# The first back phase of a four-layer network, as a two-stage software pipeline over unrolled chunks

### What is the reference?

```python
# _ss2d, after the scan; D = 192 channels, L = 64*64 positions
y = out_y[:, 0] + inv_y[:, 0] + unT(out_y[:, 1]) + unT(inv_y[:, 1])
y = y.reshape(Bb, D, H, W).transpose(0, 2, 3, 1)
mu = y.mean(-1, keepdims=True)
var = y.var(-1, keepdims=True)
y = (y - mu) / jnp.sqrt(var + 1e-05) * ln_g + ln_b
y = y * jax.nn.silu(z.transpose(0, 2, 3, 1))
out = jnp.einsum('bhwd,cd->bhwc', y, out_proj_w)
# _forward of layer 0
out = relu6(_conv(x1 + x2 + x3, fc2_w, 0) * bn2_s + bn2_b)   # x3 = _ss2d(...), fc2 is 1x1
# and around it: x = x + out
```

### What does the change do?

The back phase of layer 0 gets a function of its own, `back_first`, in which the 16 chunks are unrolled; the back phase of layer 1 stays with `back_phase`. The tiles `row`, `xc`, `acc`, `gate`, `s12` and `res` exist twice, and loads are issued one or two chunks ahead. Within the turn of chunk q, VectorE centres chunk q, adds `s12` to the projection of chunk q-1, forms the direction sums of chunk q+1, scales chunk q, adds the residual of chunk q-1, and multiplies chunk q by its gate; TensorE and ScalarE are ordered alike. Stores go out from GpSimd's queue.

```diff
--- before.py
+++ after.py
@@ -1486,6 +1486,237 @@
+def back_first(nc, tag, W, dram):
+    L = W * W
+    NCH = L // CH
+    NQ = B * NCH
+    with ExitStack() as ctx:
...
+        col = [sb(f"col{i}", [C, 2, L]) for i in range(2)]
+        row = [sb(f"row{i}", [C, 2, CH]) for i in range(2)]
+        xc = [sb(f"xc{i}", [C, 2, CH]) for i in range(2)]
+        acc = [sb(f"acc{i}", [C, 2, CH]) for i in range(2)]
+        gate = [sb(f"gate{i}", [C, 2, CH]) for i in range(2)]
+        s12 = [sb(f"s12{i}", [C, CH]) for i in range(2)]
+        res = [sb(f"res{i}", [C, CH]) for i in range(2)]
...
+        gated = [sb(f"gated{u}", [C, 2, MM]) for u in range(2)]
+        summed = [sb(f"summed{u}", [C, MM]) for u in range(2)]
+        bnr = [sb(f"bnr{u}", [C, MM]) for u in range(2)]
+        ps = ctx.enter_context(nc.psum_tensor(f"{tag}_ps", [P, 8, MM], F32))
...
+        cn = [ChannelNorm(sb, sem, 2, mean[:, :], ps[0:C, 2 * u, :], ps[0:C, 2 * u + 1, :], EPS, f"cn{u}") for u in range(2)]
+        def cols(q):
+            return slice((q % NCH) * CH, (q % NCH + 1) * CH)
+        with nc.Block() as block:
+            @block.sync
+            def _(sp):
+                for dst, src in [(dsk[:, :, :], dram["dskip"]), (mean[:, :], dram["mean2"]), (lng[:, :, :], dram["lng"]),
+                                 (wout[:, :, :], dram["wout"]), (fc2[:, :], dram["fc2"]), (bn2[:, :], dram["bn2"])]:
+                    sp.dma_start(dst, src).then_inc(w_loaded, 16)
+                def load_col(b):
+                    sp.dma_start(col[b % 2][:, :, :], dram["y"][b * 4 + 4].rearrange("(h p) n -> p h n", h=2)).then_inc(col_loaded[b % 2], 16)
+                def load_rows(q):
+                    b = q // NCH
+                    sp.dma_start(row[q % 2][:, :, :], dram["y"][b * 4 + 2, :, cols(q)].rearrange("(h p) n -> p h n", h=2)).then_inc(row_loaded[q % 2], 16)
+                    sp.dma_start(xc[q % 2][:, :, :], dram["xc"][b * 2, :, cols(q)].rearrange("(h p) n -> p h n", h=2)).then_inc(row_loaded[q % 2], 16)
+                def load_gate(q):
+                    b = q // NCH
+                    sp.dma_start(gate[q % 2][:, :, :], dram["gate"][b * D:(b + 1) * D, cols(q)].rearrange("(h p) n -> p h n", h=2)).then_inc(gate_loaded[q % 2], 16)
+                def load_s12(q):
+                    b = q // NCH
+                    sp.dma_start(s12[q % 2][:, :], dram["s12"][b * C:(b + 1) * C, cols(q)]).then_inc(s12_loaded[q % 2], 16)
+                def load_res(q):
+                    b = q // NCH
+                    sp.dma_start(res[q % 2][:, :], dram["x"][b * C:(b + 1) * C, cols(q)]).then_inc(res_loaded[q % 2], 16)
+                load_rows(0)
+                load_col(0)
+                load_rows(1)
+                load_gate(0)
+                load_s12(0)
+                load_res(0)
+                load_gate(1)
+                load_col(1)
+                for q in range(NQ):
+                    if q + 2 < NQ:
+                        sp.wait_ge(acc_step, 4 * q + 4)
+                        load_rows(q + 2)
+                    if q % NCH == NCH - 1 and q // NCH + 2 < B:
+                        load_col(q // NCH + 2)
+                    if q + 1 < NQ:
+                        if q > 0:
+                            for u in range(2):
+                                sp.wait_ge(sum_done[u], q)
+                            load_s12(q + 1)
+                            sp.wait_ge(out_sent[(q - 1) % 2], 16 * ((q - 1) // 2 + 1))
+                            load_res(q + 1)
+                        else:
+                            load_s12(1)
+                            load_res(1)
+                    if q + 2 < NQ:
+                        for u in range(2):
+                            sp.wait_ge(gate_done[u], 2 * q + 2)
+                        load_gate(q + 2)
+                for i in range(2):
+                    sp.wait_ge(out_sent[i], 16 * (NQ // 2))
+            @block.gpsimd
+            def _(pool):
+                for q in range(NQ):
+                    b = q // NCH
+                    pool.wait_ge(chunk_out, 2 * q + 2)
+                    pool.dma_start(dram["out"][b * C:(b + 1) * C, cols(q)], res[q % 2][:, :]).then_inc(out_sent[q % 2], 16)
+            @block.tensor
+            def _(pe):
+                def mean_sum(q):
+                    pe.wait_ge(acc_step, 4 * q + 4)
+                    for u in range(2):
+                        cn[u].tensor_mean(pe, [acc[q % 2][:, h, u * MM:(u + 1) * MM] for h in range(2)])
+                def project(q):
+                    for u in range(2):
+                        for h in range(2):
+                            pe.wait_ge(gate_done[u], 2 * q + h + 1)
+                            last = pe.matmul(ps[0:C, 4 + u, :], wout[:, h, :], gated[u][:, h, :], start=(h == 0), stop=(h == 1))
+                        last.then_inc(projected[u], 1)
+                def fc(q):
+                    for u in range(2):
+                        pe.wait_ge(sum_done[u], q + 1)
+                        pe.matmul(ps[0:C, 6 + u, :], fc2[:, :], summed[u][:, :], start=True, stop=True).then_inc(fc_done[u], 1)
+                pe.wait_ge(w_loaded, 16 * 6)
+                mean_sum(0)
+                for q in range(NQ):
+                    if q > 0:
+                        fc(q - 1)
+                    for u in range(2):
+                        cn[u].tensor_var(pe, q)
+                    if q + 1 < NQ:
+                        mean_sum(q + 1)
+                    project(q)
+                fc(NQ - 1)
+            @block.scalar
+            def _(act):
+                act.preload_act_table_set("natural_log_exp_and_others")
+                act.wait_ge(w_loaded, 16 * 6)
+                def relu(q):
+                    for u in range(2):
+                        act.wait_ge(fc_done[u], q + 1)
+                        act.activation(bnr[u][:, :], ps[0:C, 6 + u, :], ACT.Relu, bias=bn2[:, 1:2], scale=bn2[:, 0:1]).then_inc(bn_done[u], 1)
+                for q in range(NQ):
+                    for u in range(2):
+                        cn[u].scalar_square(act, q)
+                    if q > 0:
+                        relu(q - 1)
+                    for u in range(2):
+                        cn[u].scalar_rstd(act, q)
+                    for u in range(2):
+                        for h in range(2):
+                            cn[u].ready(act, q, h)
+                            act.activation(gated[u][:, h, :], cn[u].cen[:, h, :], ACT.Identity,
+                                           bias=lng[:, h, 1:2], scale=lng[:, h, 0:1]).then_inc(affine[u], 1)
+                relu(NQ - 1)
+            @block.vector
+            def _(dve):
+                dve.wait_ge(w_loaded, 16 * 6)
+                dve.tensor_tensor(dsum[:, :, 0:2], dsk[:, :, 0:2], dsk[:, :, 2:4], ALU.add).then_inc(d_sum, 1)
+                dve.wait_ge(d_sum, 1)
+                dve.tensor_tensor(dsum[:, :, 2:3], dsum[:, :, 0:1], dsum[:, :, 1:2], ALU.add).then_inc(d_sum, 1)
+                dve.wait_ge(d_sum, 2)
+                def direction_sum(q):
+                    b, p = q // NCH, q % 2
+                    if q % NCH == 0:
+                        dve.wait_ge(col_loaded[b % 2], 16 * (b // 2 + 1))
+                    dve.wait_ge(row_loaded[p], 32 * (q // 2 + 1))
+                    for h in range(2):
+                        dve.tensor_tensor(square(acc[p][:, h, :], W), square(row[p][:, h, :], W),
+                                          order_view(col[b % 2][:, h, :], 1, (q % NCH) * (CH // W), CH // W, W), ALU.add).then_inc(acc_step, 1)
+                    for h in range(2):
+                        dve.wait_ge(acc_step, 4 * q + 1 + h)
+                        dve.scalar_tensor_tensor(out=acc[p][:, h, :], in0=xc[p][:, h, :], scalar=dsum[:, h, 2:3], in1=acc[p][:, h, :],
+                                                 op0=ALU.mult, op1=ALU.add).then_inc(acc_step, 1)
+                def add_shortcut(q):
+                    dve.wait_ge(s12_loaded[q % 2], 16 * (q // 2 + 1))
+                    for u in range(2):
+                        dve.wait_ge(projected[u], q + 1)
+                        dve.tensor_tensor(summed[u][:, :], ps[0:C, 4 + u, :], s12[q % 2][:, u * MM:(u + 1) * MM], ALU.add).then_inc(sum_done[u], 1)
+                def add_residual(q):
+                    p = q % 2
+                    dve.wait_ge(res_loaded[p], 16 * (q // 2 + 1))
+                    for u in range(2):
+                        dve.wait_ge(bn_done[u], q + 1)
+                        dve.scalar_tensor_tensor(out=res[p][:, u * MM:(u + 1) * MM], in0=bnr[u][:, :], scalar=6.0,
+                                                 in1=res[p][:, u * MM:(u + 1) * MM], op0=ALU.min, op1=ALU.add).then_inc(chunk_out, 1)
+                direction_sum(0)
+                for q in range(NQ):
+                    for u in range(2):
+                        cn[u].vector_centre(dve, q, [acc[q % 2][:, h, u * MM:(u + 1) * MM] for h in range(2)])
```

(57 more changed lines are left out.)

### What did one profiled run look like?

The page is one execution under the profiler, slowest core; times in us unless marked ns, Lnnn a source line. Parts: engine busy times, 40 slices in busy tenths (PEclk is TensorE's granted clock), DMA queues, the critical chain, the costliest instruction groups (busy, mean ns, idle before and its releaser), DMA issues. The chain is left out here.

```text
span 9653.1 us, 121305 instructions
## 1 busy us (share of the span) xinstructions
PE 7564.1 (78%) x32268; PEld 3413.4 (35%) x32268; DVE 7952.5 (82%) x6373; ACT 6141.2 (64%) x10208; POOL 6033.1 (62%) x3246
## 2 busy tenths in 40 slices
PE   8996688788887888888888866589678887777777
PEld 2332344344443444444344432133234443222322
DVE  8896699999999999999999965576479998886555
ACT  2222788888888888888888863211288988112545
POOL 2222799999999999999999960000189999000000
PEclk9998899999999999999999987699889999887777
DMA  1323466565556656556556665301246666210000
GB/s 50 87 66 88 104 156 152 137 159 146 147 147 151 151 138 162 140 140 159 145 146 150 154 165 144 100 24 35 59 123 149 151 153 154 64 46 18 14 15 18
DMA packets 389630, 1087.46 MB, mean 113 GB/s; under 512 B 92696, under 2 KB 95412, under 8 KB 384514
## 3 DMA queue, kind: packets, MB, share of 16 engines
q1 hardware_dynamic: 379652, 1019.76, 42.4%
q0 software_dynamic: 6880, 52.35, 2.1%
q10 hardware_dynamic: 2688, 11.02, 0.4%
HBM read 857.33 MB, written 225.53 MB: 112 GB/s over the span
## 5 line engine op out<-in xcount | busy, mean ns | idle before, releaser
L617 POOL TENSOR_TENSOR scan_hc<-scan_h,scan_crep 128x1024 f32<-128x1024 f32 x1920 | 4513.0, 2374 | 81.7 <-PE scan_ps_y L313 65.2
L562 DVE TENSOR_TENSOR_SCAN scan_h<-scan_dA,scan_carry,scan_ps_b 128x1024 f32<-128x1024 f32 x1536 | 3535.9, 2336 | 341.4 <-PE scan_ps_b L305 94.6
L419 ACT ACTIVATE scan_dA<-scan_drep,scan_rates 128x1024 f32<-128x1024 f32 x1928 | 2206.6, 1145 | 728.6 <-DVE scan_h L562 719.8
L313 PE MATMUL scan_ps_y<-scan_hc,scan_sel 128*64 128x512 f32 x7712 | 2092.2, 621 | 2.5 <-POOL scan_hc L617 2.5
L460 ACT ACTIVATE scan_outer<-scan_duT,scan_bT 128x192 f32<-128x192 f32 x5168 | 1971.2, 442 | 0.1
L305 PE MATMUL scan_ps_b<-scan_ident,scan_duT 128*128 128x128 f32 x7696 | 1058.2, 281 | 764.3 <-DVE scan_h L562 764.3
L305 PEld LDWEIGHTS scan_ps_b<-scan_ident,scan_duT 128*128 128x128 f32 x7696 | 836.5, 142 | 1396.4 <-DVE scan_h L562 1350.2
L305 PE MATMUL scan_ps_b<-scan_ident,scan_outer 128*128 128x128 f32 x7696 | 1064.4, 282 | 242.7 <-DVE scan_h L562 145.4
L554 DVE TENSOR_TENSOR scan_ps_b<-scan_ps_b,scan_brep 128x1024 f32<-128x1024 f32 x960 | 1159.9, 1208 | 29.6 <-PE scan_ps_b L305 24.4
L305 PEld LDWEIGHTS scan_ps_b<-scan_ident,scan_outer 128*128 128x128 f32 x7696 | 835.1, 142 | 956.4 <-DVE scan_h L562 543.3
L562 DVE TENSOR_TENSOR_SCAN scan_h<-scan_dA,scan_ps_b 128x1024 f32<-128x1024 f32 x384 | 861.1, 2276 | 127.9 <-PE scan_ps_b L305 92.0
(11 more groups left out here) (210 smaller groups left out, 8319.4 us busy)
## 6 DMA issues: line engine op xcount, KB each, us to landing
scan_crep<-scratch_c SPq DMA_DIRECT2D x1296, 256.0 KB, 5.0
scan_brep<-scratch_b SPq DMA_DIRECT2D x648, 256.0 KB, 6.1
scan_drep<-scratch_delta SPq DMA_DIRECT2D x492, 256.0 KB, 8.5
scratch_y<-scan_ysb SPq DMA_DIRECT2D x164, 384.0 KB, 4.5
scan_xu<-scratch_xc SPq DMA_DIRECT2D x84, 512.0 KB, 7.3
scratch_delta<-scan_delta SPq DMA_DIRECT2D x84, 512.0 KB, 7.3
scan_yfwd<-scratch_y SPq DMA_DIRECT2D x80, 384.0 KB, 7.8
scan_xu<-scratch_xc SPq DMA_DIRECT2D x168, 128.0 KB, 8.8
```

The source lines that it names most:

```text
L313: last = pe.matmul(ps_y[k * QD:(k + 1) * QD, g, :], sel[:, :], hc[:, i % HRING, k * MM:(k + 1) * MM], start=(pair == 0), stop=(pair == 2 * ...
L419: act.activation(dA[:, i % ARING, :], drep[parity][g][:, :], ACT.Exp, scale=rates[parity][:, col:col + 1]).then_inc(exp_done, 1)
L562: dve.tensor_tensor_scan(h[:, i % HRING, step], dA[:, i % ARING, step], ps_b[:, i % 2, step], start, ALU.mult, ALU.add).then_inc(scan_done, 1)
L617: pool.tensor_tensor(hc[:, i % HRING, :], h[:, i % HRING, :], crep[slot][:, :], ALU.mult).then_inc(prod_done, 1)
```

### How fast was the old version?

| | before |
|---|---|
| median of 3 runs | 9671.5 us (9667.2 to 9677.83) |
| profiled execution, its time / its span | 9654.61 us / 9653.1 us |
| PE busy (TensorE matmul) | 7564.1 us (78%) |
| DVE busy (VectorE) | 7952.5 us (82%) |
| ACT busy (ScalarE) | 6141.2 us (64%) |
| POOL busy (GpSimd) | 6033.1 us (62%) |
| mean granted TensorE clock | 0.927 of full speed |
| memory traffic | 1087.46 MB, mean 113 GB/s |
| first back phase, first load of its data to last store issued | 5722.1 to 6213.6 us |

### Did it help?

Run time went down by 1.8%.

The changed kernel takes 9493.15 us in the median of 4 runs (9478.93 to 9502.19), the kernel before 9674.67 us (9667.2 to 9682.49): a ratio of 0.9818 with a 95% interval of 0.9806 to 0.9831, or 164 to 188 us saved. 9533 us was predicted, with 9502 as the lower end of the range.

What follows compares the result with a forecast made beforehand. The chain through one chunk was taken to bound the phase, with VectorE's work setting the pace after the change: 16 x 18 = 288, plus 16, plus 26, is 330 us for 468, 138 saved: 9533 us, range 9502 to 9575.

Steps and rivals of the forecast that it cites:

- the chain through one chunk: Back phase of layer 0: no engine or transfer full; 16 chunks pass one after another, 29.2 us each, 468 us in all.
- what a turn of VectorE costs: Each chunk in the changed phase: 18 us, from about 16.3 of VectorE work and some 1.7 of remaining waits.
- leftover waits: VectorE in each chunk: of 13.6 us idle, some 1.7 us remain once the neighbouring chunk's sums fill the gaps.
- filling and draining the pipeline: Start and end of the 16 chunks: 16 us added once to 16 x 18 us.
- The work: VectorE's busy time in the phase: about 16.3 us a chunk, from 260.0 us over 16 chunks.
- Late loads: Row loads queued behind 3 MB column loads, each 14 us of transfer: 26 us for the three after the first.
- the gaps by their sum: VectorE's idle in one chunk: mean 5.7, deviation 2.1, projection 4.5, ReLU 1.3, together 13.6 us, filled by the neighbouring chunk's sums.
- a mixture of both speeds: TensorE's 28 matmuls a chunk: between 24 us at the mean's rate and 12.6 at the variance's, just below VectorE.
- second floor of 311 us: Transfers of the phase: 70.2 MB at 226 GB/s take 311 us from 5722, ending at 6033, close to VectorE's end.
- The rival: In-order queues lock both chunks together: 29.2 us chain plus about 1.3 a chunk, giving 9692 us; chance of slower 0.03.

### Why was the prediction right in direction and too small?

**Main cause.** The changed phase, counted from its first weight load to the next phase's, went from 498.2 to 326.7 us because two chunks are in flight: VectorE fills its waits for one with work on the other, and TensorE, idle less, runs at its higher clock for longer (mean granted clock 0.90 against 0.74). VectorE's waits inside the phase fell from 205.2 to 42.2 us. With the serial order alone put back, and double tiles, early loads, unrolling and the separate store queue kept, the phase took 497.0 us and the kernel 1.0001 of the time before. With the order kept and the load tiles single again, the phase took 337.9 us; with the stores back on ScalarE's queue, 325.5 us.

**What bounds the phase before: right.** The prediction said that no engine and no queue was full and that the chain through one chunk, 29.2 us, set the pace. Earlier loads without the new order changed nothing, which shows it.

**The term that failed: what a turn of VectorE costs.** The prediction took 18 us a chunk, 16.3 of work and 1.7 of leftover waits, and 16 us on top for filling and draining the pipeline. That was too much, and neither the 1.7 nor the 16 was worked out from a row. The steady turn took 15.70 us, with VectorE busy in all of it. Three parts of that, over the phase:

- Leftover waits with filling and draining were put at 43 us (16 x 1.7 + 16). They were 17.5 us (6.6 + 4.9 + 4.7 + 1.3), and all in the first two turns, the last and those behind a late load. The error is 25.7 us.
- The work was put at 261 us. Back to back, the same 320 instructions cover 252.5 us, since the end of one overlaps the start of the next. The error is 8.3 us.
- Late loads were put at 26 us, also without a working, and were 24.7 us (8.08, 7.34 and 9.30), in the three turns that the prediction meant.

Together 330 us predicted for the stretch of all chunks, and 294.7 us (252.5 + 42.2) measured. These 35 us are most of the 40 us between 9533 and 9493 us; the remaining 5 us are within what the rest of the kernel varies by.

**Why no wait is left.** The prediction filled the gaps by their sum and did not ask which work stands in which gap. In the changed kernel the 6.2 us of direction sums stand between centring and scaling, where square, variance and reciprocal deviation need their time, and 6.0 us of scaling, residual and gate products stand where TensorE takes the next chunk's mean; in the last turn, which has no sums, VectorE waited 4.46 us there. With the sums moved behind the scaling, and nothing else changed, this wait came back in each turn (4.19 + 0.43 us), a turn took 23.9 us and the phase 418.8 us. More than half of the gain (92.1 of 171.5 us) hangs on this one place.

**TensorE: right, and with more weight than it was given.** The prediction expected a mixture of both speeds with TensorE just below VectorE. The mean granted clock rose from 0.74 to 0.90 over the chunks and to 1.00 in the steady turn, where TensorE's 12.74 us lie below VectorE's 15.70 us. The clock followed the order: behind 7.6 us of idle time the eight matmuls of the mean took 6.9 us before, behind 1.29 us of idle time they take 3.67 us now, so the two levels of 1.2 and 2.4 GHz both show. The Trainium skill, "TensorE: Matmul & The Clock Gate", section "Part 1: The HAM clock gate (the "warmup" mystery)", says that "the default state is throttled, and activity releases the throttle"; these two numbers agree. A serial order with needless matmuls in the gaps, at a granted clock of 0.96, took 421.7 us, 75.3 us less than the serial order without them. The needless matmuls brought the mean's to 3.67 us in 11 of 16 chunks, and such a chunk took 23.6 us, against 29.2 us before and 15.70 us in the steady turn. So of the 13.5 us that a steady turn saves, the faster matmuls by themselves, in the serial order, give 5.6 us; the other 7.9 us come from the second chunk's work in VectorE's waits. The rise of the clock was needed too: with all 28 matmuls at the slow rate of the mean, TensorE's 24 us, an estimate from the rows before, would have set the turn.

**The loads: the size right, the reason only in part.** The prediction put the late rows down to the queue behind 3 MB of column data. For the first of the three waits the trace bears this out: the load it ended on, issued behind the second image's column load, took 31.2 us to land, where the median is 12.4. The loads that ended the two later waits landed within 11.1 and 12.7 us, but were issued late: SyncE works through its list in order, and stood at the residual load until a store had landed; beside a column load that store took 15.3 and 15.4 us, where the median is 3.7. With the two later column loads cut into quarters over four turns, these two waits fell from 16.6 to 11.4 us together and the phase from 326.7 to 323.7 us. How much of the rest is this order of the issues and how much the bytes stays open: no run separates them, and over the three turns from each column load on the DMA engines' busy share was 0.96 and 0.97, near the 1.01 of the opening burst. The expected second floor of 311 us for the transfers was close to the 326.7 us that the phase took, but it is no floor: it rests on the 226 GB/s of the opening burst, and later stretches moved up to 249 GB/s and more (252 over the 54.5 us around the second late load).

**Double tiles.** The Trainium skill, "Trainium Kernel Development and Optimization", section "Best Practices", advises "Double-buffer for performance: Overlap DMA with compute". In this phase it gave little, and the order of the work decided: double load tiles, with a moved place of two column loads, were worth 11.2 us with the new order (337.9 against 326.7 us), and with the old order, together with early loads, unrolling and the store's queue, 1.2 us (498.2 against 497.0 us).

**The rival.** The prediction's way to a slower kernel was that in-order queues lock the two chunks together at 30.5 us a turn. Nothing of that appeared: a steady turn took 15.70 us, and the late loads were VectorE's only long waits between the first two turns and the last.

### What carries over to other kernels?

Where no engine is full and one chain through several engines sets the pace, give the busiest engine a second chunk to work on, and price the turn at that engine's work, back to back, wherever every wait has independent work that is longer standing in it. Look at each wait by itself and not at their sum: moving one piece of 6.2 us from ahead of the scaling to behind it cost 92 us here. Expect the other engines' waits to shrink as well, add the bytes a turn must move as a second limit, and look for loads that stand behind a wait for a store in the order of the queue that issues them.

### What did the runs show of the hardware that was not expected?

A wait of VectorE cost more than its own length. With the direction sums moved behind the scaling, the wait ahead of the scaling was 4.6 us a turn, but the turn grew by 8.2 us (15.7 to 23.9): the mean's matmuls, behind 8.70 us of idle time, took 6.20 instead of 3.67 us, at a granted clock of 0.59 against 1.00 in the steady turn, and VectorE waited for the mean and the projection too. That the clock made these further waits is argued from the rows, not shown: in that order the mean also has only some 3.6 us of VectorE's work beside it instead of 6.0, and no run kept the clock up there.

A short idle time did not always leave the clock up. In the serial order with needless matmuls, the mean's matmuls came behind 1.65 to 1.68 us of idle time in 15 chunks; they took 3.67 us in 11 of them, and 5.4 or 7.1 us in four.

A burst of loads at the start did not show the most that the transfers reach: it moved 225 GB/s, the 16.5 us behind it (5749.5 to 5766.0) 249 GB/s with loads alone, and one steady turn of the changed kernel (5819.1 to 5834.8), with loads and a store under way, 249 GB/s as well.
